# Transpositions of split tokens on TensorE, from f32 operands to fp32r operands

## The diff under test

The set-up makes a copy of the identity in fp32r. The five transpositions of split tiles take the tile as fp32r, without the bit-cast, with this identity, and write `p_t` bit-cast to fp32r. The four others are left as they were. The waits and the order of steps are the same.

```diff
+        w.ident_r = sb("ident_r", [P, P], F32R)
...
+            nc.gpsimd.tensor_copy(w.ident_r[:], w.ident[:]).then_inc(g_order, own.one())
...
+            def transposes_r(step, g, src, psum):
+
+                own.wait_ge(moved_t, nth_t[step, g])
+                for j in range(G):
+                    last = nc.tensor.transpose(p_t[:, j * P:(j + 1) * P].bitcast(F32R), src[:, j, :], w.ident_r[:])
+                last.then_inc(psum, 1)
...
-                    transposes(step, g, lambda j: split[k][:, j, :].bitcast(F32), P, t_psum[k])
+                    transposes_r(step, g, split[k], t_psum[k])
                 if step == "T3":
                     own.wait_ge(moved_on["A"][0], moved_on["A"][1]["A", g] + 1)
-                    transposes(step, g, lambda j: split[3][:, j, :].bitcast(F32), P, t_psum[3])
+                    transposes_r(step, g, split[3], t_psum[3])
```

## What the kernel has to compute

```python
h = _L0_tok_ref(x, outcomes, timestamps, ...)
h = h + _L0_attn_ref(_layernorm(h, axis=-1), L0_attn_E, L0_attn_Dx, L0_attn_Dy)
h = h + _L0_ffn_ref(_layernorm(h, axis=-1), ...)     # top 2 of 8 experts, hidden 128
h = h + _L1_attn_ref(_layernorm(h, axis=-1), ...)
h = h + _L1_ffn_ref(_layernorm(h, axis=-1), ...)     # top 2 of 8 experts, hidden 256
```

## Where the time went without the edit

| what | value |
|---|---|
| time, median of 3 (lowest, highest) | 1566.06 us (1562.96, 1568.91) |
| the profiled execution: its time, its span | 1562.64 us, 1560.9 us |
| busy: TensorE, VectorE, ScalarE, GpSimd | 1388.0, 1171.5, 861.9, 779.2 us |
| share of the chain of waits: TensorE, VectorE | 66%, 22% |
| of it transpositions at L582 into `p_t` from split tiles | 6% |
| transpositions of split tiles: count, busy, mean | 640, 100.5 us, 281 ns |
| fp32r products of 512 columns from `xs` into `p_h` at L588: count, mean | 768, 411 ns |
| largest waits of TensorE in the steady part: L703 on `acc` of VectorE at L979 | 37.2 us in 32 times |

### Its profile

The page is one execution under the profiler, slowest core; times in us unless marked ns, Lnnn a source line. Parts: engine busy times, 40 slices in busy tenths (PEclk is TensorE's granted clock), DMA queues, the critical chain, the costliest instruction groups (busy, mean ns, idle before and its releaser), DMA issues.

```text
span 1560.9 us, 25779 instructions
## 1 busy us (share of the span) xinstructions
PE 1388.0 (89%) x7648; PEld 898.0 (58%) x7648; DVE 1171.5 (75%) x4687; ACT 861.9 (55%) x1702; POOL 779.2 (50%) x944
## 2 busy tenths in 40 slices
PE   1257789999999999999999999999999999999987
PEld 1145566566666666566666666666666566666543
DVE  2244677888888788888888778888888877887663
ACT  0112346666656656666666656566565655566664
POOL 5423454555555454555555555565555545553331
PEclk9966889999999999999999999999999999999999
DMA  5001112222223222323323223332322213322222
GB/s 84 17 11 38 38 39 63 66 59 66 52 56 69 50 57 67 70 62 69 67 46 69 52 56 67 69 70 62 69 52 60 67 42 67 68 66 59 59 61 49
DMA packets 84222, 90.15 MB, mean 58 GB/s; under 512 B 42226, under 2 KB 45106, under 8 KB 84082
## 3 DMA queue, kind: packets, MB, share of 16 engines
q1 hardware_dynamic: 73122, 82.87, 24.2%
q0 software_dynamic: 4096, 4.20, 1.5%
q10 hardware_dynamic: 6864, 1.44, 0.7%
HBM read 83.04 MB, written 5.44 MB: 57 GB/s over the span
## 4 chain that ended last, share of the span: by engine, by line
PE 66%; DVE 22%; issue 3%; DMA 3%; POOL 2%; ACT 1%; SPq 0%; POOLq 0%; DVEq 0%; ACTq 0%
PE p_y L703 19%; PE p_h L587 13%; PE p_h L588 11%; PE p_t L582 6%; PE p_a L636 4%; PE p_a L649 4%; DVE live L1010 2%; PE p_a L606 2%; DVE s_b L867 2%; DVE part L979 2%; PE p_b L673 2%; DVE pm L893 2%; DVE acc L979 1%; DVE s_a L867 1%; PE p_b L628 1%
## 5 line engine op out<-in xcount | busy, mean ns | idle before, releaser
L802 ACT ACTIVATE hid<-p_h,f_b 128x512 f32<-128x512 f32 x768 | 479.3, 687 | 181.3 <-PE p_h L588 180.6
L571 POOL TENSOR_TENSOR acc<-acc,part 128x512 f32<-128x512 f32 x192 | 245.5, 1279 | 423.9 <-DVE part L979 423.9
L703 PE MATMUL p_y<-hid,f_w 128*64 128x512 f32 x1536 | 403.4, 626 | 47.5 <-DVE acc L979 37.2
L587 PE MATMUL p_h<-xs,f_w_hi 128*128 128x512 f32 x768 | 346.7, 451 | 7.4 <-ACT hid L802 7.4
L588 PE MATMUL p_h<-xs,f_w_lo 128*128 128x512 f32 x768 | 315.7, 411 | 0.0
L587 PEld LDWEIGHTS p_h<-xs,f_w_hi 128*128 128x128 f32 x768 | 150.9, 196 | 158.0 <-issue 72.3
L703 PEld LDWEIGHTS p_y<-hid,f_w 128*64 128x64 f32 x1536 | 85.7, 137 | 168.8 <-issue 100.1
L508 POOL TENSOR_TENSOR split<-z,split 128x256 fp32r<-128x256 f32 x128 | 94.8, 741 | 156.6 <-ACT split L736 156.6
L588 PEld LDWEIGHTS p_h<-xs,f_w_lo 128*128 128x128 f32 x768 | 152.8, 199 | 22.5
L854 DVE TENSOR_SCALAR z<-h_ring,st,rs 128x64 f32<-128x64 f32 x512 | 128.8, 316 | 44.5 <-POOL rs L558 39.2
L979 DVE SCALAR_TENSOR_TENSOR part<-p_y,f_b,wb 128x512 f32<-128x512 f32 x192 | 142.2, 740 | 22.0 <-PE p_y L703 21.8
(11 more groups left out here) (191 smaller groups left out, 2386.9 us busy)
## 6 DMA issues: line engine op xcount, KB each, us to landing
wb<-gates SPq DMA_DIRECT2D x128, 512.0 KB, 6.3
r_b<-norms SPq DMA_DIRECT2D x32, 258.0 KB, 3.2
gates<-gt SPq DMA_DIRECT2D x256, 4.0 KB
out<-h_ring SPq DMA_DIRECT2D x32, 128.0 KB, 6.6
xin<-in_L_tok_h_q,idx_all POOLq DMA_INDIRECT x128, 2.5
st_w1b<-in_L_ffn_W ACTq DMA_DIRECT2D x2, 512.0 KB
f_w<-in_L_ffn_W SPq DMA_DIRECT2D x3, 256.0 KB
st_w1a<-in_L_ffn_W SPq DMA_DIRECT2D x2, 256.0 KB
```

The costliest lines, as they stand in the source:

```text
L571: nc.gpsimd.tensor_tensor(acc[layer][q][:], acc[layer][q][:], part[layer][:, p % 2, :], ALU.add).then_inc(acc_ready[layer][p], 1)
L587: nc.tensor.matmul(dst, hi, moving, start=True, stop=False)
L703: last = nc.tensor.matmul(p_y[half * D:half * D + D, :], (w.f0_w2, w.f1_w2)[layer][:, 2 * p + half, c, :], hid[layer][:, s % (HID0, HID1)[ ...
L802: last = nc.scalar.activation(hid[layer][:, s % bufs, half, :], p_h[pair][:, half, :], ACT.Gelu, bias=(w.f0_b1, w.f1_b1)[layer][:, 2 * p + ...
```

## Expected

The prediction took TensorE to set the pace: 160 quartets saving 4 x 0.024 = 0.096 us each give 15 us, of which about two thirds, 10 us, arrive. It forecast 1556 us, range 1548 to 1568 us.

## Timing with the edit

Faster: a run takes 1.1% less time than it did.

The changed kernel takes 1548.51 us (median of 4, 1547.4 to 1552.71) against 1566.6 us before (median of 4): ratio 0.9892, 95% interval 0.9865 to 0.9918. That is 18.1 us less; the two profiled executions, 1562.64 and 1547.99 us, lie 14.7 us apart.

What follows compares the result with a forecast made beforehand.

Steps and rivals of the forecast that it cites:

- TensorE sets the pace, so time taken from it arrives: Steady part: TensorE busy 384 of 400 us; time off a quartet that waits for nothing comes off the end if VectorE keeps up.
- The load bounds, and a start of a transposition in the rounded type costs 0.085 us: Split-tile quartets: the weight load limits how close transpositions start, 0.085 us apart instead of 0.109 us.
- The weight load would be that of the router products, 191 ns, and still allow 0.085 us: Split-tile transpositions: load cost read from router products, also 128x128 split tiles, 191 ns against 141 ns, starts 0.085 us apart.
- A quartet saves 0.096 us, 15 us in all, and two thirds arrive, 10 us: 160 quartets: 4 x 0.024 us each; about two thirds arrive, as TensorE waits at down products and VectorE has 17% free.
- The granted clock stays as it is: Steady part: an unwritten assumption; the prediction gives a granted clock of 0.97 and no size for any change in it.
- the longer load in transposition mode: Split-tile transpositions: streaming kept, load 191 ns; 8 us more, 1574 us, or 32 us if all 640 pay; slower: 0.10.
- the mode moving 4-byte values at one rate: Split-tile transpositions: old rate whatever the type, nothing changes, 1566 us; no chance of its own, within 0.5%: 0.36.

Runs made afterwards that it cites:

- the doubled fp32r one: The changed kernel with every quartet of fp32r transpositions of split tiles issued twice into the same bank: 1595.51 us, ratio 1.0183 to the kernel before.

## Review

### Why the prediction was right about the way and short on the size

The main cause of the gain is that an fp32r transposition streams its 128 columns in less time (starts 62 to 86 instead of 109 ns apart) on an engine that sets the pace: 8 of the 13.5 us by which 25 steady rounds got shorter. The other 5 us come from fewer stretches at half clock. The kernel went from 1566.6 to 1548.5 us, 18.1 us less, where 1556 us, 10 us less, was forecast; that is half a microsecond inside the lower end of the stated range, 1548 to 1568 us.

- **TensorE sets the pace, so time taken from it arrives.** Right, but for what its waits took back. In the steady part it was busy 96% of the time, and the rounds without a clock stretch shrank from 42.67 to 42.39 us.
- **The load bounds, and a start of a transposition in the rounded type costs 0.085 us.** Right in effect. The sum takes it that 128 columns in that type stream fast enough for the load to bound; no row or run of before shows this, it was the author's estimate. The run of the changed kernel showed it: starts within a quartet went from 108, 109, 109 ns to 62, 65, 86 ns, so a column took 109 / 128 = 0.85 ns in f32 and, in the first gap, 62 / 128 = 0.48 ns in fp32r. The fp32r up products of 512 columns start 0.235 us apart, 0.46 ns a column. The last gap, 86 ns, is that of the loads (86 and 85 ns).
- **The weight load would be that of the router products, 191 ns, and still allow 0.085 us.** Wrong, by two errors that cancelled, which is luck. The load of a transposition stayed at 140 ns. And the 0.085 us of the quartet of router products was an average over uneven gaps: in the trace of the kernel before, the starts of the very quartet that it was read from lie 27, 112 and 111 ns apart. Written as an ordinary fp32r product, with the load of 191 ns, the transposition had starts 59, 111 and 112 ns apart, and the kernel took 1563.1 us, as long as before within the noise. Had the load really been that one, nearly nothing would have been gained. A timeline row of four instructions gives no gaps; they have to be read one by one.
- **A quartet saves 0.096 us, 15 us in all, and two thirds arrive, 10 us.** The sum was about right, as two sizes were wrong in opposite directions. The saving per quartet was too small: the next step starts 0.14 us sooner behind the quartets of the steps T2, T4 and T6 and 0.06 us sooner behind T7's. The share that arrives was too large: about half. In a round without a clock stretch TensorE's work shrank by 0.55 us, but its waits for VectorE grew by 0.27 us (those for its tile `m_c` from 0.15 to 0.32 us, which takes T4's 0.14 us, and those for its tile `part` from 0.57 to 0.67 us), so the round got 0.28 us shorter, 32 x 0.28 = 9 us. Behind the fifth quartet, T3's, TensorE waits for VectorE anyway: with that one issued twice the rounds without a clock stretch stayed at 42.36 us. With the clock stretches filled away in both kernels, the one with f32 took 1536.9 us and the one with fp32r (but for T4) 1529.2 us, 8 us apart.
- **The granted clock stays as it is.** This step was never written, and it is the one that failed: the forecast gives a granted clock of 0.97 and then has no term for it in the sum. TensorE fell to half clock for 3.4 us once in most rounds, right behind a wait of 1.2 us for VectorE, and such a round is 1.3 us longer (43.99 against 42.67 us). The change cut these rounds from 21 to 17 of 25. In the profiled pair the 25 rounds got 13.5 us shorter: 25 x 0.33 = 8 us by faster transpositions (0.28 us in a round without a stretch, 0.35 us in one with it), 4 x 1.3 = 5 us by fewer stretches. That the stretches have this price is shown and not only argued: with one quartet of transpositions issued twice in front of that wait, and so a wait of 1.0 us, the kernel before did more work in 1536.9 us, 30 us less, with none of the 25 rounds long.
- **The ways to the other side** (the longer load in transposition mode; the mode moving 4-byte values at one rate) were both excluded by the starts (62 to 86 ns against 109) and by the load that stayed at 140 ns.

Why the changed kernel has four such rounds fewer can be read from the traces, though no run varied it alone. The wait ahead of the place is 1.19 us in every round of both kernels, so it was not a shorter wait. In rounds that follow each other the stretches start 44.37 us apart, while from one such wait to the next it is mostly 44.12 us before and 43.87 us after; so the stretch comes later behind the wait from round to round, by mostly 0.25 us before and 0.5 us after. In the 25 rounds of either kernel it never started more than 1.49 us behind the end of the wait: then a round had none, and the next stretch came early again. Shorter rounds reach that point sooner, about every 5 rounds before and every 3 after. By this reading the fewer stretches follow from the faster transpositions. The gap between the medians (18.1 us) and the profiled pair (14.7 us) lies within the scatter of the executions, 1563.0 to 1568.9 us before and 1547.4 to 1552.7 us after; no run splits it further.

### What to carry to other kernels

Where data is already stored in the rounded type, transpose it in that type, in transposition mode and not as a product with the identity: the starts, 0.109 us apart in f32, then lay 0.062 to 0.086 us apart, and as a product nothing was gained that rises above the noise. Read the starts of such a group one by one, as a mean hides a short first gap. Credit such a gain slot by slot, by what the next instruction waits for, then look at what the waits of a whole round take back: here half. Look at the granted clock round by round before summing: here filling one wait of the engine with useless work was worth 30 us, more than the change.

### What was not expected of the hardware

- More work made the kernel faster: 128 more transpositions, 1566.8 to 1536.9 us, since the granted clock of the steady part went from 0.97 to 1.00. With the wait for `acc` at 1.19 us (both kernels, and the doubled fp32r one) and 1.10 us most rounds had a stretch at half clock; at 1.00, 0.94 and 0.66 us none had. These runs differ in the work put in front of the wait as well as in the wait; which of the two decides is not shown.
- The two savings don't simply add: with one f32 quartet (step T4's) issued twice the kernel before ran at full clock and the changed one did not, and took 1552.4 us, 15.5 us more than the kernel with the slower transpositions. The waits that were left, 1.00 and 1.10 us, differ by 0.1 us.
- The load of a 128x128 split tile took 141 ns for an f32 transposition and 140 ns for an fp32r one, and 191 ns for the same fp32r tile in an ordinary product; the router products' loads took 191 ns too.
